# Attention over sixteen turns: every engine's turn loop written out

### What does this kernel compute?

```python
q = rotary((x @ wq).reshape(b, s, 32, 16)); k = rotary((x @ wk).reshape(b, s, 32, 16))
v = (x @ wv).reshape(b, s, 32, 16)
scores = jnp.einsum('bqhd,bkhd->bhqk', q, k) * scale
scores = jnp.where(causal[None, None], scores, jnp.finfo(scores.dtype).min)
probs = jax.nn.softmax(scores, axis=-1)
out = jnp.einsum('bhqk,bkhd->bqhd', probs, v).reshape(b, s, d) @ wo

x = x + 0.5 * lora_ffn(norm(x))
x = x + sparse(norm(x))
x = x + 0.5 * lora_ffn(norm(x))
x = x + 0.5 * binary_ffn(norm(x))
x = x + attention(norm(x))
x = x + 0.5 * binary_ffn(norm(x))
```

### What does the change do?

The helper that runs the turns on each of the five engines (SyncE's queue, TensorE, ScalarE, GpSimd, VectorE) no longer makes a loop: all 16 turns are written out one after the other, with their number, buffer and cycle as constants, so that every wait, address and slice in them is a constant. What a turn computes and its order are the same.

```diff
-        def turns(eng, turn, steps=None, per=0):
-
-            turn(0, 0, 0)
-            rounds = (GROUPS - 4) // NBUF
-            with eng.Fori(0, rounds) as i:
-                if steps:
-                    steps.enter(i, per * NBUF)
-                for k in range(NBUF):
-                    turn(i * NBUF + (1 + k), (1 + k) % NBUF, i + (1 + k) // NBUF)
-                if steps:
-                    steps.leave(rounds)
-            for G in range(1 + rounds * NBUF, GROUPS):
+        def turns(eng, turn):
+
+            for G in range(GROUPS):
                 turn(G, G % NBUF, G // NBUF)
...
-            turns(dve, turn, own, 6)
+            turns(dve, turn)
```

### What does the profiler show before the change?

The page is one execution under the profiler, slowest core; times in us unless marked ns, Lnnn a source line. Parts: engine busy times, 40 slices in busy tenths (PEclk is TensorE's granted clock), DMA queues, the critical chain, the costliest instruction groups (busy, mean ns, idle before and its releaser), DMA issues. The chain is left out here.

```text
span 1170.5 us, 23699 instructions
## 1 busy us (share of the span) xinstructions
PE 1054.7 (90%) x6366; PEld 653.7 (56%) x6366; DVE 779.3 (67%) x2303; ACT 569.2 (49%) x1186; POOL 281.5 (24%) x514
## 2 busy tenths in 40 slices
PE   1799999999899999079999899989989999998998
PEld 1688788888678788013344344434433444436887
DVE  2677666775556666187888788868867888803464
ACT  1444445443223333006466566656656666784332
POOL 1244777442235665620000000000000000000031
PEclk7799999999889999558799999999998999999999
DMA  8500000000003233544323224333331443000012
GB/s 260 178 1 0 1 0 1 0 1 1 36 16 94 81 97 91 107 90 56 56 43 48 44 39 56 56 58 56 46 50 22 56 56 56 3 1 1 0 55 90
DMA packets 46056, 58.67 MB, mean 50 GB/s; under 512 B 12136, under 2 KB 24808, under 8 KB 45936
## 3 DMA queue, kind: packets, MB, share of 16 engines
q1 hardware_dynamic: 39360, 55.27, 22.9%
q10 hardware_dynamic: 6576, 1.99, 1.1%
HBM read 40.07 MB, written 16.78 MB: 49 GB/s over the span
## 5 line engine op out<-in xcount | busy, mean ns | idle before, releaser
L1216 ACT ACTIVATE att_probs<-att_scores 128x512 f32<-128x512 f32 (+3 forms) x768 | 328.3, 494 | 191.3 <-PE att_scores L1148 169.8
L1272 DVE CUSTOM_DVE_ANT_0 att_ring<-att_ring,att_behind 128x128 f32<-128x128 f32 (+3 forms) x512 | 248.8, 501 | 70.9 <-PE att_ring L1120 62.6
L1120 PE MATMUL att_ring<-att_k_rows,att_q_rows 96*128 96x512 bf16 (+3 forms) x768 | 235.1, 350 | 40.1 <-DMA att_k_rows<-k_parts 31.0
L1144 PE MATMUL att_scores<-att_q_rows,att_k_rows 99*128 99x512 bf16 (+3 forms) x768 | 230.6, 338 | 22.2 <-issue 12.1
L1120 PEld LDWEIGHTS att_ring<-att_k_rows,att_q_rows 96*128 96x128 bf16 x768 | 67.0, 99 | 205.9 <-DVE att_part_max L1272 95.6
L1276 DVE TENSOR_REDUCE att_part_max<-att_ring 128x1 f32<-128x512 f32 x256 | 176.0, 687 | 8.6 <-PE att_ring L1120 8.1
L1159 PE MATMUL att_o<-att_probs,att_v_rows 128*32 128x512 f32 (+3 forms) x1536 | 160.8, 497 | 0.0
L1241 POOL COPY att_v_rows<-v_then_o 128x512 f32 (+1 forms) x16 | 9.8, 613 | 485.5 <-PE att_o L1159 485.4
L1144 PEld LDWEIGHTS att_scores<-att_q_rows,att_k_rows 99*128 99x128 bf16 x768 | 74.6, 99 | 85.6 <-ACT att_probs L1216 40.7
L1148 PE MATMUL att_scores<-att_ident_b,att_causal 128*128 128x128 bf16 x512 | 109.6, 222 | 0.0
L375 PE MATMUL ffn_y_bank<-w_hi,ffn_xt_lo 128*128 128x512 f32 x192 | 82.7, 430 | 1.6 <-DVE x L562 1.6
(11 more groups left out here) (170 smaller groups left out, 1860.9 us busy)
## 6 DMA issues: line engine op xcount, KB each, us to landing
att_q_rows<-q_parts SPq DMA_DIRECT2D x96, 128.0 KB, 4.4
att_k_rows<-k_parts SPq DMA_DIRECT2D x90, 128.0 KB, 6.8
q_parts<-qkv_parts SPq DMA_DIRECT2D x48, 128.0 KB, 2.3
k_parts<-qkv_parts SPq DMA_DIRECT2D x48, 128.0 KB, 2.3
x<-in_L_attn_data SPq DMA_DIRECT2D x4, 1024.0 KB, 12.3
out<-x SPq DMA_DIRECT2D x16, 256.0 KB, 2.0
v_then_o<-in_L_ffn_W_base SPq DMA_DIRECT2D x1, 1024.0 KB, 6.7
mask_in<-in_L_attn_mask SPq DMA_DIRECT2D x1, 1024.0 KB, 9.3
```

Source lines behind the costliest of these rows:

```text
L1120: nc.tensor.matmul(bank[:, 0:w], q_rows[buf][0:ROWS, h, i * P:(i + 1) * P], k_rows[buf][0:ROWS, h, half * D:half * D + w], start=True, sto ...
L1144: last = nc.tensor.matmul(bank[:, 0:z - a], k_rows[buf][0:ROWS + 3, h, j * P:(j + 1) * P], q_rows[buf][0:ROWS + 3, h, a:z], start=True, st ...
L1216: nc.scalar.activation(probs[j % 2][:, h, a:z], scores[n % NBANK][:, 0:z - a], ACT.Exp, scale=float(HD) ** -0.5).then_inc(exped, 1)
L1272: nc.vector.tensor_tensor_reduce(out=bank[:, 0:w], in0=bank[:, 0:w], in1=behind[:, D - w:D], scale=1.0, scalar=NEG, op0=ALU.add, op1=ALU.m ...
```

### How long did it take before?

| | before |
|---|---|
| time, median of 3 | 1173.97 us (1173.14 to 1175.14) |
| profiled execution, its own time | 1172.38 us |
| its span | 1170.5 us |
| PE busy | 1054.7 us, 90% |
| DVE busy | 779.3 us, 67% |
| ACT busy | 569.2 us, 49% |
| instructions in the span | 23699 |
| attention stage, from its first v copy to its last | 497.7 to 1005.8 us |

### Did it help?

| | before | after |
|---|---|---|
| time, median of 4 | 1173.56 us (1170.37 to 1175.14) | 1142.53 us (1141.25 to 1146.44) |
| span of the profiled execution | 1170.5 us | 1140.8 us |
| instructions in the span | 23699 | 20896 |
| copy of v at the start of turn 13 | 975.00 us | 946.04 us |

A forecast was written before the change was run, and what follows sets the result against it. The prediction took TensorE to bound the attention, busy 30.44 of 31.52 us in an ordinary turn. From 1173.97 us it took 21.7 for the jumps and 5 for register work: 1147.3, said as 1147 us, range 1140 to 1153.

The forecast's parts named there:

- the jumps back cost 21.7 us: Turns 4, 7 and 10 of the loop: standstill plus lower clock behind it cost 5.6 + 6.6 + 9.5 = 21.7 us.
- the register work in front of waits gives 5 us, between nothing and 8.8: Loop's 12 turns: constants save register work before waits; turn 13 0.73 us less, 8.8 us for all; 5 us taken.
- all engines jump at the same time, so nobody covers it: Start of turns 4, 7, 10: TensorE's three stops of about 4 us, 12.1 us in all, are on the path.
- the entry into the loop is free: Entry into the loop: taken as costing nothing, so no gain was counted for it.
- straight code keeps up: Code behind the loop: fetching straight code seems to keep up, TensorE busy 30.45 of 30.79 us.
- The rival: All 12 turns: code met first is fetched late, 7.2 us each, 65 us more, about 1239 us; chance of slower 0.03.

### Why was the prediction nearly right?

**Main cause.** The kernel became faster because no engine goes back to code far behind it any more. In the old loop the three turns that begin a new round took 37.14, 38.14 and 40.97 us, and now take 30.78, 30.78 and 30.79: 23.9 of the 29.2 us that turns 2 to 12 gave. With TensorE alone kept in the loop and every other engine written out, the kernel took 1168.1 us, and the whole loss lay in those three turns (26.1 us over ordinary turns of 30.67). With a short jump put at the same three places in otherwise written-out code it took 1145.0 us, 0.42 to 0.44 us for each jump read in a turn. TensorE's taken branch lasted 4.2 to 4.4 us in the first of these runs and 0.21 us in the second. So a jump as such is cheap, and going back to code three turns behind is what costs; distances between these two were not measured. The trace has the rest of the chain. In each of the three jumps of the kernel before, a packet of instructions starts 0.7 to 1.5 us after TensorE falls idle and takes 0.9 to 1.5 us, and TensorE starts 1.9 us after its end. In turns 7 and 10 it stands still again 3.5 to 3.6 us after it started, with neither jump nor wait in the program. And the queue whose count follows TensorE's loop brings 11 packets fewer in the kernel after.

The Trainium skill, page "Runtime: NRT & Kernel Launch", section "Instruction fetch mechanics", says that a jump whose target is outside the little code held on chip must first fetch it by DMA, while straight code is fetched ahead. The traces agree on both sides: about 4 us of idle time at a far jump, 0.42 us in the turn at a short one, 30.79 us for straight turns. The packets of the queue that follows TensorE's loop, 0.85 MB in 52, are as large as the blocks of 16 KiB that the section names; those of the queue that follows the other engines' loops are 8.2 KB each (0.56 MB in 68), and there the measurement decides.

**The step "the jumps back cost 21.7 us": right.** It was read as the excess of turns 4, 7 and 10 over an ordinary turn of the loop, stop and clock together, and all of it went. Of the 23.9 us against a turn of today, 14.45 were standstill and 9.45 were longer busy time of the same matmuls, most of it for a lower clock: in turn 10, after 4.3 us of idle time and around the second stop, TensorE's granted clock was 0.50 from 876 to 884 us, the lower of its levels of 1.2 and 2.4 GHz.

**The step "the register work in front of waits gives 5 us, between nothing and 8.8": under-sized, and its mechanism was wrong.** The eight ordinary turns gave 5.34 us, 0.67 each, and the three others 0.74 each on top of their excess: 29.24 - 21.69 = 7.55 us. The caution was misplaced; turn 13, which had stood written out before, showed the whole of it (0.73 us a turn), only for 11 turns and not for 12, as turn 1 gave nothing. But the counts of TensorE's waits are not what cost. With TensorE looping alone, its counts in registers, an ordinary turn took 30.67 us. With VectorE looping alone it took 31.36, against 30.79 with all written out. There the sequencer works out, from the loop's variable, which slice of the output tile to write; the product starts 0.34 us later, twice a turn, and TensorE waits for the bank it frees. That it is the address and not the count of the wait ahead of it is read from the trace: around 838.7 us of the run with VectorE looping the register work of the wait runs at 838.45 us, ahead of the reciprocal's end at 838.69 us, and the two register instructions of the output's line stand between that end and the product at 839.12 us. No run of its own shows it, and the remaining 0.16 to 0.21 us of an ordinary turn's loss were not traced to an engine.

**The step "all engines jump at the same time, so nobody covers it": only partly so.** In the trace of the kernel before, the branches ahead of turn 4 stand at 638.1 us on GpSimd, 657.2 on SyncE, 667.9 on VectorE, 668.5 on ScalarE and 668.9 on TensorE, so only three of them fall together. Three jumps of TensorE alone cost 26.1 us, of VectorE alone 14.4, of the four engines other than TensorE 10.9, and of all five together 21.7. The prices don't add. That the stops lie beside one another would be a reason, but no run shows it, and it leaves open why VectorE alone costs more than four engines together. The three jumps are cheaper with all engines looping than with TensorE alone by 4.4 us. These excesses are read from one profile each; the times bear the last one out, for with jumps at the old price the kernel with TensorE alone looping would take about 1163 us (an estimate: 1171.7 us less 0.8 us in each of 11 turns, by which its ordinary turns are shorter), and all its ten executions took 1165.9 us or more.

**The steps "the entry into the loop is free" and "straight code keeps up": right.** Turn 1 took 44.50 us and takes 44.56; written-out turns take 30.8 to 30.9 us, with 31.15 us in turn 5 and 31.03 in turn 12 as the only larger ones. The rival, by which each written-out turn would pay 7.2 us for late code, did not come.

**The sum.** 1147 was said and 1142.5 measured, inside 1140 to 1153. Of the 4.5 us, 2.5 are the under-sized term; the rest lies within the scatter of the kernel before (1170.37 to 1175.14 us). With TensorE alone looping, putting the row loads later shortened the stops only from 4.3 to 3.4, 4.2 to 3.9 and 4.4 to 3.9 us, so the queueing behind them is the small part. What fills the 1.9 us between the packet's end and TensorE's start is open.

### What carries over to other kernels?

Look in the trace at the first instructions of a loop's later rounds. Where the engine that bounds the kernel is idle for nothing that the profile shows and the clock is low behind it, the price of a jump is the excess of that round's first part over the others, and three such jumps were worth nearly 2% here. Write the loop out on every engine that feeds the bound one, not on that one alone: with only TensorE written out the kernel was still 17 us slower than with all of them, of a gain of 31 us. And a slice worked out from the loop's variable costs in the instruction that uses it, where a count in a register cost TensorE nothing.

### What was not expected of the hardware?

- TensorE can stop a second time in straight code after a far jump: 1.6 us in turns 7 and 10 of the kernel before, 1.7 us in turn 4 when only TensorE loops, and never with the row loads put off. Where it came, the next packet of instructions had started 1.5 to 2.3 us after TensorE was back; where it didn't, 0.4 or 0.5 us after. Turn 4 of the kernel before had no second stop, and its jump was the cheapest, 5.6 us.
- Turns 7 and 10 of the kernel before had the same two stops (3.8 and 1.6, 4.3 and 1.6 us) and yet cost 6.6 and 9.5 us. The difference is the clock: the granted clock was back at 1.00 in 780 to 784 us, 10 us into turn 7, but 0.50 in 876 to 884 us and 0.88 in 884 to 892 us of turn 10, whose matmuls took 35.09 us against 32.64:

```profile
780.00:784.00 4.00, 4.00 (x27) 1.50 (x25) 3.85 (x12) 3.42 (x8) 0.00 (x0) 1.00 0.25 38
876.00:884.00 8.00, 6.43 (x24) 3.50 (x23) 4.26 (x14) 3.73 (x7) 0.00 (x0) 0.50 0.69 110
884.00:892.00 8.00, 7.97 (x48) 3.06 (x46) 6.81 (x23) 5.04 (x12) 0.00 (x0) 0.88 0.00 1
```

- One engine jumping alone can cost more than all five jumping together: 26.1 us for three jumps of TensorE alone against 21.7 us. Why is open.
- An ordinary turn with TensorE in the loop and all others written out took 30.67 us, 0.12 us less than with TensorE written out too. Why is open.
- VectorE, busy 26.87 of 31.36 us in its loop, still costs TensorE 4.8 us for each of its jumps, though its own stop was 2.9 us: in that turn TensorE's busy time rose from 30.75 to 32.43 us at a mean granted clock of 0.95.
